# First node product beside the edge sums, one table per layer, routing inside the projection's block, early weight loads, parted solver transfers

## The diff under test

The W1 product of the first layer moves into the first edge-sum block (`node_sums`), which writes x plus that product to a scratch array y; the first layer reads y and makes the W2 product alone. Each layer has one table in place of two, and the adds of a step wait for the adds of the step before. The weights of both layers, and the first row groups of the second, are loaded from within the edge-sum blocks. The routing runs as part of the projection's block, where TensorE makes one tile before it. In `chunk_products` and `recur` the loads of blocks and the stores of inverses are issued in four parts between other steps, dec has four buffers in place of two, and the unit matrices are copied from a stored pattern.

```diff
+def node_sums(nc, K, E, src, dst, dstrows, x, table, w1d, y):
...
+        w1 = P.sb("w1", [128, KC, D])
+        xin = [P.sb(f"xin{u}", [R, G, D]) for u in range(2)]
+        xn, feat = P.sb("xn", [R, G, D]), P.sb("feat", [128, KC, GR])
+        total = [P.ps(f"total{v}", [R, 512]) for v in range(V4)]
+        turned = [P.ps(f"turned{k}", [128, 512]) for k in range(2)]
...
+                def leave_y(i, b):
+                    q, u = i * AB + b, b % 2
+                    sp.wait_ge(y_ready, q + 1)
+                    halves(sp, yrows[:, bass.ds(q * G, G), :], xin[u][:], y_out[u])
...
+                load(0, 0)
+                load_x(0, 0)
+                sp.dma_start(w1[:], w1d.rearrange("(k p) n -> p k n", p=128)).then_inc(wld, 16)
...
+                def add(q, p, earlier):
+                    hold(pool, K, idx_ready, q + 1)
+                    if earlier is not None:
+                        hold(pool, K, added[1 - p], earlier * V4 * 16)
+                    for v in reversed(range(V4)):
+                        hold(pool, K, comb_ready, (q + 2) * V4 - v)
+                        pool.indirect_dma_start(table, bass.IndirectOffsetOnAxis(ap=sidx[p][:, v:v + 1], axis=0),
+                                                comb[p][v][:], None, bounds_check=N + V4 * R - 1, oob_is_err=True,
+                                                compute_op=ALU.add).then_inc(added[p], 16)
...
+                def node(i, b):
+                    dve.wait_ge(x_in[b % 2], (i * 2 + b // 2 + 1) * 32)
+                    spread(xin[b % 2], nrstd[b % 2], nshift[b % 2], nstat_ready)
...
+                def out(q, u, g):
+                    dve.wait_ge(afull, q * G + g + 1)
+                    dve.tensor_tensor(xin[u][:, g, :], acc[g % 2][0:R, :], xin[u][:, g, :], ALU.add).then_inc(afree, 1)
+                def step(i, b, again, more):
+                    q, u = i * AB + b, b % 2
+                    ni, nb = (i, b + 1) if b + 1 < AB else (i + 1, 0)
+                    if more:
+                        compare(ni, nb)
+                    out(q, u, 0)
+                    out(q, u, 1)
+                    if more:
+                        node(ni, nb)
+                        place(ni, nb, again)
+                    out(q, u, 2)
+                    out(q, u, 3)
+                    dve.drain().then_inc(y_ready, 1)
+                node(0, 0)
+                compare(0, 0)
+                place(0, 0, False)
...
+                def turn(q):
+                    pe.wait_ge(xn_ready, q + 1)
+                    for k in range(KC):
+                        pe.wait_ge(tfree, q * KC + k + 1)
+                        for g in range(G):
+                            m = pe.transpose(turned[k % 2][:, g * R:(g + 1) * R], xn[:, g, k * 128:(k + 1) * 128], K.ident[0:R, 0:R])
+                        m.then_inc(tfull, 1)
+                def step(i, b, more):
+                    q, p = i * AB + b, b % 2
+                    pe.wait_ge(eq_ready, q + 1)
+                    pe.wait_ge(normed, q + 1)
+                    for v in reversed(range(V4)):
+                        pe.wait_ge(comb_ready, (q + 1) * V4 - v)
+                        for a in range(v, V4):
+                            m = pe.matmul(total[v][:, :], eq[p][:, V4 * a + v, :], gath[b][:, a, :], start=(a == v), stop=(a == V4 - 1))
+                        m.then_inc(summed, 1)
+                    pe.wait_ge(tfree, q * KC + KC + 2)
+                    for g in range(G):
+                        pe.wait_ge(afree, q * G + g + 1)
+                        for k in range(KC):
+                            m = pe.matmul(acc[g % 2][0:R, :], feat[:, k, g * R:(g + 1) * R], w1[:, k, :], start=(k == 0), stop=(k == KC - 1))
+                        m.then_inc(afull, 1)
+                    if more:
+                        turn(q + 1)
+                pe.wait_ge(wld, 16)
...
+                    act.wait_ge(src_in[b], 16)
+                    act.wait_ge(row_in[b], 16)
+                act.wait_ge(wld, 16)
+                for u in range(2):
+                    act.wait_ge(x_in[u], 32)
+                act.dma_start(table.rearrange("(p t) w -> p (t w)", p=128).rearrange("p (n c) -> p n c", c=3 * W),
+                              K.zero[:, 0:3 * W].unsqueeze(1).to_broadcast([128, NT // 384, 3 * W])).then_inc(zeroed, 16)
...
+                def step(i, b, again, more):
+                    q = i * AB + b
+                    leave(i, b, again)
+                    if more:
+                        norm(q + 1, (b + 1) % AB)
+                        node(q + 1, (b + 1) % 2)
+                        turn(q + 1)
...
                         load(i * AB + b + AB, b)
+                E.begin(sp)
...
-                def add(q, p):
+                def add(q, p, earlier):
                     hold(pool, K, idx_ready, q + 1)
+                    if earlier is not None:
+                        hold(pool, K, added[1 - p], earlier * V4 * 16)
                     for v in reversed(range(V4)):
                         hold(pool, K, comb_ready, (q + 3) * V4 - v)
-                        pool.indirect_dma_start(tables[p], bass.IndirectOffsetOnAxis(ap=sidx[p][:, v:v + 1], axis=0),
+                        pool.indirect_dma_start(table, bass.IndirectOffsetOnAxis(ap=sidx[p][:, v:v + 1], axis=0),
                                                 comb[p][v][:], None, bounds_check=N + V4 * R - 1, oob_is_err=True,
                                                 compute_op=ALU.add).then_inc(added[p], 16)
...
+    def begin(sp):
+        for t, a in E.loads:
+            sp.dma_start(t[:], a).then_inc(E.wld, 16)
+        for g in range(G):
+            sp.dma_start(E.gbias[:, g, :], w["gateb"].to_broadcast([R, ER])).then_inc(E.wld, 16)
+    E.begin = begin
...
+    def begin(sp):
+        for t, a in E.loads:
+            sp.dma_start(t[:], a).then_inc(E.wld, 16)
+        for u in range(2):
+            halves(sp, E.hin[u][:], E.hrows[:, u * G:u * G + G, :], E.h_in[u])
+            halves(sp, E.xin[u][:], E.xrows[:, u * G:u * G + G, :], E.x_in[u])
+    E.begin = begin
+    return E
...
                 def load_agg(n, u):
-                    halves(sp, agg[u][:], trows[0][:, bass.ds(n * G, G), :], a_in[u])
-                    halves(sp, odd[u][:], trows[1][:, bass.ds(n * G, G), :], o_in[u])
+                    halves(sp, agg[u][:], trows[:, bass.ds(n * G, G), :], a_in[u])
...
+                ztab = table1.rearrange("(p t) d -> p t d", p=128)
                 ZT = NT // 128 // 4
                 with pool.Fori(0, ZT) as i:
-                    hold(pool, K, tfull, i * (2 * KC) + 1)
-                    for t in range(2):
-                        pool.dma_start(ztabs[t][:, bass.ds(i * 4, 4), :], K.zero[:, 0:D].unsqueeze(1).to_broadcast([128, 4, D])).then_inc(z_out, 16)
-                pool.wait_ge(z_out, ZT * 2 * 16)
+                    hold(pool, K, tfull, i * (KC + CU - 1) + 1)
+                    pool.dma_start(ztab[:, bass.ds(i * 4, 4), :], K.zero[:, 0:D].unsqueeze(1).to_broadcast([128, 4, D])).then_inc(z_out, 16)
+                pool.wait_ge(z_out, ZT * 16)
...
                     def node(g):
                         pe.wait_ge(afree, m0 + (G if d else 0) + g + 1)
                         for k in range(KC):
-                            pe.matmul(acc[g % 2][0:R, :], featA[:, k, g * R:(g + 1) * R], w1[:, k, :], start=(k == 0), stop=False)
-                        for k in range(KC):
-                            m = pe.matmul(acc[g % 2][0:R, :], featB[:, k, g * R:(g + 1) * R], w2[:, k, :], start=False, stop=(k == KC - 1))
+                            m = pe.matmul(acc[g % 2][0:R, :], featB[:, k, g * R:(g + 1) * R], w2[:, k, :], start=(k == 0), stop=(k == KC - 1))
                         m.then_inc(afull, 1)
...
-                pe.wait_ge(xn_ready, 1)
-                for k in range(KC):
-                    turn(0, k, xn)
+                        if more and 2 <= h < 4:
+                            if h == 2:
+                                pe.wait_ge(an_ready, n + 2)
+                            turn(t1, 2 * h - 4, agg[1 - u])
+                            turn(t1, 2 * h - 3, agg[1 - u])
...
                 def mean(u):
-                    dve.tensor_tensor(recip[:], agg[u][:, :, D], odd[u][:, :, D], ALU.add)
-                    dve.drain()
-                    dve.tensor_scalar(recip[:], recip[:], 1.0, None, ALU.max)
+                    dve.tensor_scalar(recip[:], agg[u][:, :, D], 1.0, None, ALU.max)
                     dve.drain()
                     dve.reciprocal(recip[:], recip[:])
                     dve.drain()
                     for g in range(G):
-                        dve.tensor_tensor(agg[u][:, g, 0:D], agg[u][:, g, 0:D], odd[u][:, g, 0:D], ALU.add)
-                    dve.drain()
-                    for g in range(G):
                         dve.tensor_scalar(agg[u][:, g, 0:D], agg[u][:, g, 0:D], recip[:, g:g + 1], None, ALU.mult)
```

(149 more changed lines are left out.)

704 lines of the change are left out of this document (389 added, 315 removed).

## What the kernel has to compute

```python
deg = maximum(segment_sum(ones, dst), 1)
n = layernorm(x)
x = x + n @ W1.T + b1 + (segment_sum(n[src], dst) / deg) @ W2.T + b2      # first layer, nodes and edges
x = x + ffn(layernorm(x))            # 2 shared and 8 routed experts of width 64, top 2
h = layernorm(x)
x = x + relu((h + segment_sum(h[src], dst)) @ V1 + c1) @ V2 + c2          # second layer
h = layernorm(x)
scores = softmax(h @ Wgate)          # 4 experts, top 2: each row goes to two of four sequences
q, k, v = silu(h @ Wq), silu(h @ Wk), silu(h @ Wv)                        # 8 heads of 64, q and k normed
# per expert and head: S = S * exp(g); S = S + k (v - k S) beta; o = q S
x = x + (rmsnorm(weighted o) * silu(h @ Wg)) @ Wo
```

## The kernel as it stood

| what | us |
|---|---|
| median of three runs | 7633.9 (7633.51 to 7633.91) |
| the profiled execution, its own time | 7623.81 |
| its span | 7622.0 (granted clock 0.938 in the mean) |
| PE / DVE / ACT / POOL busy | 6580.8 / 4170.6 / 2151.2 / 2645.1 |
| first edge sums, matmuls into a_total start | 86.2 to 501.0 |
| first layer, matmuls into b_acc start | 583.2 to 2266.4 |
| second edge sums, matmuls into n_total start | 2299.6 to 2595.7 |
| second layer, matmuls into d_acc start | 2673.8 to 3337.1 |
| projection, matmuls into e_proj start | 3433.4 to 4258.7 |

### Profiler output for the unedited kernel

How to read it: one execution, slowest core, us unless ns; L and a number is a source line. 1 busy time by engine, 2 the same in 40 slices (tenths; PEclk the granted TensorE clock), 3 DMA queues, 4 the chain that set the end, 5 groups by cost and what they waited for, 6 DMA issues and landing times. The chain is left out here.

```text
span 7622.0 us, 132079 instructions
## 1 busy us (share of the span) xinstructions
PE 6580.8 (86%) x40274; PEld 4009.3 (53%) x40274; DVE 4170.6 (55%) x11340; ACT 2151.2 (28%) x3838; POOL 2645.1 (35%) x1770
## 2 busy tenths in 40 slices
PE   2549999999986599959999877689999989997999
PEld 0214444444432255534444455478888878886444
DVE  2645544454424345456666656556666656665655
ACT  0211111111111112111111344345554545553221
POOL 1750000000008500002222378666665757312432
PEclk8779999999998799979999999899999999998999
DMA  9673333322117867634555787755555464545664
GB/s 268 127 140 116 109 98 92 109 81 59 43 34 151 155 169 180 176 119 160 172 177 175 242 273 252 231 136 138 141 139 143 127 159 126 143 126 135 183 174 134
DMA packets 823418, 1126.32 MB, mean 148 GB/s; under 512 B 440093, under 2 KB 486053, under 8 KB 822630
## 3 DMA queue, kind: packets, MB, share of 16 engines
q1 hardware_dynamic: 597894, 762.01, 35.9%
q0 software_dynamic: 218176, 318.70, 16.2%
q10 hardware_dynamic: 7200, 44.13, 2.0%
HBM read 615.29 MB, written 508.47 MB: 147 GB/s over the span
## 5 line engine op out<-in xcount | busy, mean ns | idle before, releaser
L1999 DVE SCALAR_TENSOR_TENSOR c_S<-c_S,kg_total,c_sg 64x64 f32<-64x64 f32 x2560 | 717.1, 280 | 467.2 <-PE c_sg L1884 417.7
L1284 PE MATMUL e_proj<-e_w,e_feat 128*125 128x512 f32 x1920 | 825.9, 593 | 51.8 <-DMA e_feat<-h3T 51.8
L1284 PEld LDWEIGHTS e_proj<-e_w,e_feat 128*125 128x125 f32 x1920 | 360.9, 188 | 516.8 <-issue 516.8
L1648 POOL TENSOR_TENSOR kg_inverse<-kg_inverse,kg_tmp 128x480 f32<-128x480 f32 (+30 forms) x248 | 488.1, 1968 | 36.3 <-issue 15.2
L1646 POOL TENSOR_TENSOR kg_tmp<-kg_blocks,kg_inverse 128x480 f32<-128x480 f32 (+30 forms) x248 | 462.2, 1864 | 47.3 <-issue 42.7
L303 PE MATMUL a_total<-a_gath,a_eq 125*125 125x512 f32 x400 | 221.0, 718 | 280.7 <-ACT a_gath L321 280.7
L1306 POOL DMA_INDIRECT rows<-e_row,e_ix x160 | 227.5, 1422 | 644.8 <-DVEq L1355 335.7
L1896 PE MATMUL c_yb<-c_X,c_td 128*128 128x128 f32 x2560 | 341.1, 288 | 115.3 <-ACT c_td L1946 57.3
L1873 PE MATMUL c_us<-c_S,c_wq 128*128 128x128 f32 x2560 | 401.9, 292 | 7.2 <-DVE c_S L1999 1.3
L1896 PEld LDWEIGHTS c_yb<-c_X,c_td 128*128 128x128 f32 x2560 | 310.8, 198 | 145.3 <-issue 143.8
L540 PE MATMUL b_acc<-b_wdown,b_hid 128*125 128x512 f32 x800 | 373.1, 615 | 16.0 <-DVE b_x2n L706 16.0
(11 more groups left out here) (363 smaller groups left out, 12659.2 us busy)
## 6 DMA issues: line engine op xcount, KB each, us to landing
f_comp<-rows SPq DMA_DIRECT2D x160, 516.0 KB
c_comp<-rows SPq DMA_DIRECT2D x160, 516.0 KB
tables<-k_zero ACTq DMA_DIRECT2D x2, 21546.0 KB
tables<-k_zero POOLq DMA_DIRECT2D x42, 1024.0 KB, 6.7
bk<-f_pk SPq DMA_DIRECT2D x160, 256.0 KB
aq<-f_pq SPq DMA_DIRECT2D x160, 256.0 KB
c_X<-rows SPq DMA_DIRECT2D x160, 256.0 KB
c_qk<-aq SPq DMA_DIRECT2D x160, 256.0 KB
```

Of the source, the lines that this page charges most:

```text
L1284: m = pe.matmul(proj[g % 2][j][:], feat[u][:, k, g * R:(g + 1) * R], wt[:, j, k, :], start=(k == 0), stop=(k == KC - 1))
L1648: eng.tensor_tensor(r[:, 0:m, h0:h1, m:32], r[:, 0:m, h0:h1, m:32], t, ALU.subtract)
L1999: mm = dve.scalar_tensor_tensor(S[1 - s][h, p, v, :], S[s][h, p, v, :], g.total[h, bass.ds(r * 8 + s * 4 + p, 1)], sg[h, s, p, :], ALU.mul ...
```

## A guess before measuring

TensorE bounds the first layer; GpSimd is busy 160 of 190 us in the second edge sums. Terms -270 + 100 + 60 - 80 - 40 - 55 = -285 us take 7634 to about 7350; likeliest 7365, range 7250 to 7490.

## On the chip

Run time went down by 2.8%.

The changed kernel takes 7412.4 us (median of four runs, 7404.2 to 7420.4) where the kernel before takes 7633.7 (median of four runs); the ratio is 0.9717, 95% interval 0.9705 to 0.9729. That is inside the range forecast, 47 us above the likeliest case.

A forecast was written before the change was run, and what follows sets the result against it.

The forecast's parts named there:

- TensorE limits the first layer: First layer: TensorE works 187 of 190 us; moving out 640 W1 records saves about 285 us, 320 overlapped transposes some 35 more.
- The deduction of 2.5 us a group: First layer: gate arithmetic on VectorE keeps half its cover of node matmuls, so 2.5 us per group come off the gain.
- The product costs 100 us in the first edge sums: First edge sums: with the W1 product the stage ends near 600 us instead of 502, 100 us lost.
- TensorE's 25 us and VectorE's 26: First edge sums, per step: TensorE needs about 25 us at full clock, VectorE about 26; estimate 28 instead of about 17.5.
- The opening: First edge sums: one table of 21.5 MB zeroed instead of two opens the steps about 80 us sooner.
- the forecast's own sum: First edge sums: 28 us a step for about 17.5, steps opening about 80 us sooner, taken together as 100 us lost.
- Adds that land in series cost 3 us a step: Second edge sums: each step waits for the earlier step's adds to land, about 3 us more per step, 60 us lost.
- Early weights shorten both hand-overs by 40 us: Starts of both layers: weights loaded early shorten them by 40 us each, entered as 80 us.
- Routing 40 us: Routing and projection: routing beside the weight loads and the first two projected tiles gives 40 us.
- solver 55 us: Last stages: the solver's parted transfers and cheaper unit matrices give perhaps 55 us.
- The way to the slower side: Both edge stages: serial adds beside other traffic take 15 us more per step, 600 in all, giving 7950; slower had chance 0.05.
- the sum's 7350: Whole kernel: the terms sum to -285 us, so 7634 becomes about 7350; the likeliest case was put at 7365.

## Afterwards

### Why the prediction was right, and where its terms missed

The kernel is 2.8% faster (7633.7 to 7412.4 us), and the main cause is that the W1 product left the stage in which TensorE was the limit for one in which it stood idle nearly half the time (102 us busy of 191). With the product alone put back the kernel took 0.9853 of before instead of 0.9717, so the move gives 104 us of the 221. By the traces it takes 289 us out of the layer and 37 out of the hand-over before it, and lengthens the first edge sums by 228. Second is the solver part: with it put back the ratio was 0.9802, 65 us. Routing inside the projection's block takes 39 us out of the trace (96.3 + 825.3 us before, 37.7 + 844.8 after); it was not run by itself. The single table and the early weights together give little: in the trace with the product put back they have taken 90 us out by the end of the first layer (first edge sums 468 us for 501, hand-over 59 for 82, layer 1649 for 1683), and the second edge sums are 78 us longer (374.5 for 296.1). The two were not run apart.

- *TensorE limits the first layer; the product's 640 records and its transposes are worth some 320 us there, less 50 for gate arithmetic that loses its cover.* The layer fell by 323 us, 289 of it by the product (1649 us with it, 1360 without, all else as changed). The mechanism was right. The deduction of 2.5 us a group, 50 in all, missed: TensorE is idle 28 us in the layer before and 19.5 us after. The other 34 us came with the single table and the early weights. The traces name half of it: with the product put back VectorE no longer adds two tables (718 us busy for 768), and the 16 us that TensorE had waited for VectorE's sums of the expert output are gone; where the rest comes from is open. The clock of that stage was read as 0.96 where the row of it has 0.97, which changes nothing.
- *The product costs 100 us in the first edge sums.* This is the term that missed: their last matmul came at 697 us, not near 600, so 196 us later than before. Three things were off. A step takes 30 us, not 28, since the moments of the next x wait for two node sums of this one: TensorE's 25 us and VectorE's 26 had been added up (by the trace they are busy some 27 and 20 us of a step), and who waits for whom had not been followed. That is some 30 us over the stage. The opening gained 46 us and not 80: the second step's adds came at 154 us instead of 200. With the product put back they came at 125, a gain of 75 us and near the 80, and the product took 29 of it back: with it x and W1 are loaded ahead of the fill, and the first add comes at 135 us, against 106 with the product put back and 111 before. Last, the forecast's own sum was wrong: 20 steps of 10.5 us more, less 80, are 130 us and not 100.
- *Adds that land in series cost 3 us a step in the second edge sums, 60 in all.* A step went from 15.8 to 20.4 us in the mean, and the stage from 296 to 370 us, 74 in all. With odd steps on a table of their own and no wait (that table neither zeroed nor read), the stage fell to 306 us, its hand-over by 21 and the kernel by 90. So the wait is 63 of the 74 us, and it costs 21 more behind the stage. The Trainium skill, "DMA: Bandwidth & Descriptors", section "Rules for kernel authors", says that an accumulating DMA reads its destination and writes it later, with nothing holding the bytes in between, so that one must wait for the semaphore of another on the same bytes. No run here has two unordered adds on the same bytes, so the loss is not shown; the runs show what the wait costs in the second edge sums, and that it is free in the first, where the step is longer: there the second table changed the end by 1.5 us.
- *Early weights shorten both hand-overs by 40 us.* The first fell by 60, but with the product put back by 23 only: the other 37 came with the product's move. The second fell by 3.6: the loads are gone from it (from the first load of the table to the layer's first product matmul is 28 us, from 58), but the last two steps' adds now land one after the other, and that took it back (without that wait the hand-over is 53 us for 78). So the 64 us of the sum that agree with the forecast's 80 are in good part another mechanism's.
- *Routing 40 us, solver 55 us.* 39 in the trace; 67 in the trace and 65 by the run with the solver parts put back.
- *The way to the slower side: adds in series take 15 us more a step than allowed in both edge stages, and the time is 7950.* It did not come: the step of the second edge sums grew by 4.6 us where 3 had been allowed, and in the first the wait cost nothing.

The changes by stage come to -323 + 196 + 74 - 60 - 4 + 1 - 39 + 2 - 67 + 1 = -219 us against -285 in the sum of the forecast. That the time lies only 62 us above the sum's 7350 is in part luck: the first edge sums took 96 us more than forecast, the second with their hand-over 50 more, and the layer, the first hand-over and the solver gave 53, 20 and 12 more, in part for other reasons than those given.

The first edge sums were held by two cycles of nearly one length. Moments moved ahead of the node sums gave nothing (0.9739), since x then came some 5 us late from a buffer that first had to be stored as y; four buffers for x alone gave some 18 us, 9 of them at the opening (0.9694); both together took the step from 30.0 to 25.6 us in the mean and the kernel to 7339.2 us (0.9614), where TensorE, busy 141 of 150 us, is the limit.

### What to carry to other kernels

Moving work under an idle engine gives what the full stage loses less what the other stage gains in length, and the second number can be set by its longest cycle of waits and not by any one engine's work (30 us a step here, with TensorE busy 27): write down, for a step, who starts only after whom, buffers and their reloads among it. When a cut of one wait shows nothing, look for a second cycle of the same length before the theory is dropped. A shared accumulation table halves the zeroing and makes each step's adds wait for those of the step before; weigh the two stage by stage. Here the second step of the first edge sums could start 75 us sooner, and in the second edge sums, where the zeroing was hidden behind the first layer, the wait cost 63 us and 21 behind them; where other work made the step longer, it cost nothing.

### What the runs showed of the hardware

An indirect add of 125 rows of 2 KB occupies GpSimd for 2.0 us and lands a median 8.9 to 10.2 us after its issue, a gather 1.3 us and 4.4 to 7.5 us. With adds in series a step of four gathers and four adds takes 20.4 us in the mean in the second edge sums and 19.9 in the first with the product put back; overlapped on two tables it takes 15.8 in the second.

After two stores of the inverses, issued back to back by GpSimd in one piece, the same engine ran one more instruction and then stood for 21 us, in which the profile shows nothing that it waited for; after a quarter of them, for 6 us.

In the first edge sums the 20 matmul records of a step's edge sums take 11.19 and 11.60 us in the kernel before, where TensorE had idled 12 and 5 us ahead of them, 9.91 as changed, where it had idled 3, and 8.75 with four buffers and early moments, where it hardly idles. The granted clock of 300 to 450 us is 0.78, 0.92 and 0.97 in the mean, with TensorE busy 97, 134 and 141 us of the 150; the traces grant only full speed, 2.4 GHz, and half of it, 1.2 GHz, at any moment. Part of the room that a new product takes in an idle stage is thus paid back by the clock: some 1.5 us a step on the edge sums here. The Trainium skill, "TensorE: Matmul & The Clock Gate", section "Part 1: The HAM clock gate", has the lower of the levels 1.2 and 2.4 GHz as the default that activity releases; the three traces agree with it, as the busier stretch has the higher mean clock.
